# First attention with fp32 probabilities: weighting in four column groups in place of a hi/lo split

## The edit

The probabilities stay fp32: ScalarE takes one exponential per slot, and no engine splits anything. The values are stored as 17 fp32 columns per head (16 features and a one for the sum), not as 33 of fp32r. Each slot has two fp32 matmuls in place of four fp32r ones; the block of 128 keys with number kt writes to partitions 32 * (kt mod 4) and on, so four partial sums arise per head, each in its own column group of TensorE. VectorE copies all 113 rows, eight DMAs gather a head where three did, and the end adds the four parts. The partial sums have a tile of their own, so `x` is kept and not loaded again. VectorE clears banks 6 and 7 once, and the row of the maximum is made in the bank of its own head.

```diff
-        vst = sb("vst", [P, KT, H, 2 * HD + 1], F32R, ph1)
+        vst = sb("vst", [P, KT, H, HD + 1], F32, ph1)
...
-                sp.dma_start(oh[f, h // 8, :], st[0:HD, :]).then_inc(S("o_in"), 16)
-                sp.dma_start(ol[f, h // 8, :], st[HD + 1:2 * HD + 1, :]).then_inc(S("o_in"), 16)
-                sp.dma_start(osum[f, h // 8, :], st[HD:HD + 1, :].unsqueeze(1).broadcast_to([1, HD, T])).then_inc(S("o_in"), 16)
+                for g in range(GROUPS):
+                    st = ostage[32 * g:32 * g + HD + 1, h % 2, :]
+                    sp.dma_start(opart[f, h // 8, g, 0, :], st[0:HD, :]).then_inc(S("o_in"), 16)
+                    sp.dma_start(opart[f, h // 8, g, 1, :], st[HD:HD + 1, :].unsqueeze(1).broadcast_to([1, HD, T]))\
+                        .then_inc(S("o_in"), 16)
...
                 for u in range(2):
-                    for part in (prob_hi, prob_lo):
-                        last = nc.tensor.matmul(bank(6 + par)[0:2 * HD + 1, 0:T],
-                                                vst[:, 2 * j + u, p * 2 + par, :],
-                                                part[:, j % BUFS, u * T:(u + 1) * T],
-                                                start=(j == 0 and u == 0 and part is prob_hi),
-                                                stop=(j == SLOTS - 1 and u == 1 and part is prob_lo))
+                    kt = 2 * j + u
+                    b = 32 * (kt % GROUPS)
+                    last = nc.tensor.matmul(bank(6 + par)[b:b + HD + 1, 0:T], vst[:, kt, p * 2 + par, :],
+                                            prob[:, j % BUFS, u * T:(u + 1) * T],
+                                            start=(kt < GROUPS), stop=(kt >= KT - GROUPS))
                 last.then_inc(S("pv_done"), 1)
...
-                    q, r = divmod(i, 4)
-                    if r < 3:
-                        pe.wait_ge(S("low_pool"), p * 24 + (3 * q + r + 1))
-                    else:
-                        pe.wait_ge(S("low_dve"), p * 8 + (q + 1))
+                    pe.wait_ge(S("exp_done"), 2 * SLOTS * p + i + 3)
                     weigh(p, par, j)
...
-                    if r < 3:
-                        nc.scalar.activation(prob_hi[:, i % BUFS, :], bank(4 + i % 2), ACT.Exp, scale=HD ** -0.5)
                     nc.scalar.activation(prob[:, i % BUFS, :], bank(4 + i % 2), ACT.Exp, scale=HD ** -0.5)\
                         .then_inc(S("exp_done"), 1)
...
-            with pool.Fori(0, PAIRS) as p:
-                for i in range(2 * SLOTS):
-                    q, r = divmod(i, 4)
-                    if r < 3:
-                        pool.wait_ge(S("exp_done"), p * 32 + (i + 3))
-                        b = i % BUFS
-                        nc.gpsimd.tensor_tensor(prob_lo[:, b, :], prob[:, b, :], prob_hi[:, b, :].bitcast(F32),
-                                                ALU.subtract).then_inc(S("low_pool"), 1)
...
-                    if (i + DVE_EARLY) % 4 == 3:
-                        k = i + DVE_EARLY
-                        q = k // 4
-                        dve.wait_ge(S("exp_done"), p * 32 + (k + 3))
-                        b = k % BUFS
-                        nc.vector.tensor_copy(prob_hi[:, b, :], prob[:, b, :]).then_inc(S("high_dve"), 1)
-                        dve.wait_ge(S("high_dve"), p * 8 + (q + 1))
-                        tt(prob_lo[:, b, :], prob[:, b, :], prob_hi[:, b, :].bitcast(F32), ALU.subtract)\
-                            .then_inc(S("low_dve"), 1)
...
-                link(tt(oh[:, m, :], oh[:, m, :], ol[:, m, :], ALU.add))
-                link(nc.vector.reciprocal(osum[:, m, :], osum[:, m, :]))
-                tt(zT[:, m, :], oh[:, m, :], osum[:, m, :], ALU.mult).then_inc(S("aT"), 1)
+                link(tt(opart[:, m, 0:2], opart[:, m, 0:2], opart[:, m, 2:4], ALU.add))
+                link(tt(opart[:, m, 0], opart[:, m, 0], opart[:, m, 1], ALU.add))
+                link(nc.vector.reciprocal(opart[:, m, 0, 1], opart[:, m, 0, 1]))
+                tt(zT[:, m, :], opart[:, m, 0, 0], opart[:, m, 0, 1], ALU.mult).then_inc(S("aT"), 1)
```

More of the change, by code:

```diff
@@ L30 @@
 SLOTS = 16
+GROUPS = 4
+O_ROWS = 32 * (GROUPS - 1) + HD + 1
 CH = M // 512
@@ L132, in perceiver_kernel @@
         loop = ExitStack()
[L133 to L137, removed]
+        prob = sb("prob", [P, BUFS, 512], F32, loop)
         rows = sb("rows", [P, 2, T], F32, loop)
         mrow = rows[:, :, :].bitcast(F32R)
-        ostage = rows[0:2 * HD + 1, :, :]
-        oh, ol, osum = x, zT, z
+        ostage = sb("ostage", [P, 2, T], F32, loop)
+        opart = sb("opart", [P, 2, GROUPS, 2, T], F32, loop)
         loop.close()
@@ L297, in perceiver_kernel @@
         M_AT = 8
-        DVE_EARLY = 1
         WEIGHT_BANK = (3, 6, 7)
@@ L373, in _ @@
                 store_kernel(n)
-            sp.wait_ge(S("kv_low"), 4 + 32)
+            sp.wait_ge(S("kv_low"), 4 + 16)
+            sp.wait_ge(S("kv_high"), 32)
             sp.wait_ge(S("mask_out"), 16)
@@ L406, in gather_head @@
                 f = slice(HD * (h % 8), HD * (h % 8 + 1))
-                st = ostage[:, h % 2, :]
-                sp.dma_start(oh[f, h // 8, :], st[0:HD, :]).then_inc(S("o_in"), 16)
-                sp.dma_start(ol[f, h // 8, :], st[HD + 1:2 * HD + 1, :]).then_inc(S("o_in"), 16)
-                sp.dma_start(osum[f, h // 8, :], st[HD:HD + 1, :].unsqueeze(1).broadcast_to([1, HD, T])).then_inc(S("o_in"), 16)
+                for g in range(GROUPS):
[3 more added lines that the diff above has]
+                        .then_inc(S("o_in"), 16)
             store_kernel(5)
@@ L494, in _ @@
             sp.wait_ge(S("aT"), 2)
-            load(x[:, :, :], A["x"].rearrange("(t p) d -> p t d", p=P), "x_in")
             for n, name in enumerate(("L0_ffn_w_gate", "L0_ffn_w_up")):
@@ L553, in fill_v @@
             def fill_v(n):
-                pe.wait_ge(S("kv_low"), 16 + n + 1)
+                if n < 4:
+                    pe.wait_ge(S("kv_low"), 16 + n + 1)
+                else:
+                    pe.wait_ge(S("kv_high"), 16 + n - 3)
                 for u in range(2):
@@ L598, in max_row @@
                 for t in range(TT):
-                    last = nc.tensor.matmul(bank(7)[96:97, t * P:(t + 1) * P], mx[:, h % 2, t:t + 1], ident[:, :],
+                    last = nc.tensor.matmul(bank(6 + h % 2)[96:97, t * P:(t + 1) * P], mx[:, h % 2, t:t + 1], ident[:, :],
                                             start=True, stop=True)
@@ L629, in pair @@
                         pe.wait_ge(S("mrow_ready"), h + 1)
+                        pe.wait_ge(S("o_staged"), h + 2)
                         max_row(h + 1)
@@ L655, in _ @@
             pe.wait_ge(S("q_lo_ready"), 2)
-            pe.wait_ge(S("kv_low"), 4 + 32)
+            pe.wait_ge(S("kv_low"), 4 + 16)
+            pe.wait_ge(S("kv_high"), 32)
             for h, n in ((0, 8), (1, 5)):
@@ L1160, in _ @@
             nc.gpsimd.memset(eps[:, :], 1e-5).then_inc(S("eps_set"), 1)
-            nc.gpsimd.memset(vst[:, :, :, HD:HD + 1].bitcast(F32), 1.0).then_inc(S("stacks_set"), 1)
+            nc.gpsimd.memset(vst[:, :, :, HD:HD + 1], 1.0).then_inc(S("stacks_set"), 1)
             pool.wait_ge(S("stacks_set"), 1)
@@ L1211, in _ @@
             chunks(7, True)
-            pool.wait_ge(S("K_out"), 17 * 16)
-            with pool.Fori(0, PAIRS) as p:
-                for i in range(2 * SLOTS):
-                    q, r = divmod(i, 4)
-                    if r < 3:
-                        pool.wait_ge(S("exp_done"), p * 32 + (i + 3))
-                        b = i % BUFS
-                        nc.gpsimd.tensor_tensor(prob_lo[:, b, :], prob[:, b, :], prob_hi[:, b, :].bitcast(F32),
-                                                ALU.subtract).then_inc(S("low_pool"), 1)
             pool.wait_ge(S("aT"), 2)
@@ L1281, in _ @@
             nc.vector.sem_inc(S("K_full"), 2)
-            for name, n in (("uv_ready", 1), ("primed", 1), ("sin_ready", 2), ("K_staged", 1), ("K_out", 16), ("o_in", 48)):
+            for name, n in (("uv_ready", 1), ("primed", 1), ("sin_ready", 2), ("K_staged", 1), ("K_out", 16), ("o_in", 128)):
                 nc.vector.sem_inc(S(name), n)
+            for b in (6, 7):
+                last = nc.vector.memset(bank(b)[:, 0:T], 0.0)
+            link(last)
             dve.wait_ge(S("x_in"), 16)
@@ L1353, in _ @@
                                         ALU.subtract).then_inc(S("q_lo_ready"), 1)
[L1355 to L1361, removed]
             bd = lambda v: v.unsqueeze(2).broadcast_to([P, LA, 2 * LA])
@@ L1404, in _ @@
                 for j in range(4):
-                    for m in (2 * j, 2 * j + 1):
-                        low_values(i, m)
                     angles(i, j + 1)
@@ L1423, in keep_max, with split_row @@
                                         negate=True).then_inc(S("m_ready"), 1)
-            def split_row(h):
+            def split_row(h, k):
                 dve.wait_ge(S("mrow_full"), h + 1)
                 dve.wait_ge(S("m_in"), 16 * h)
```

(22 more changed lines are left out.)

## What the kernel has to compute

```python
q = (x @ Wq).reshape(B, N, HEADS, hd).transpose(0, 2, 1, 3)
k = (context @ Wk).reshape(B, M, HEADS, hd).transpose(0, 2, 1, 3)
v = (context @ Wv).reshape(B, M, HEADS, hd).transpose(0, 2, 1, 3)
scores = jnp.einsum('bhid,bhjd->bhij', q, k) * scale
scores = jnp.where(context_mask[:, None, None, :], scores, max_neg)
attn = jax.nn.softmax(scores, axis=-1)
out = jnp.einsum('bhij,bhjd->bhid', attn, v)
...
x = x + _L0_xattn_ref(_layernorm(x, axis=-1), ctx_768, mask_BxS2_bf1, L0_xattn_Wq, L0_xattn_Wk, L0_xattn_Wv, L0_xattn_Wo)
x = x + _L0_attn_ref(_layernorm(x, axis=-1), L0_attn_W_qkv, L0_attn_b_qkv, L0_attn_W_out, L0_attn_b_out)
...
```

## Where the time went without the edit

| What | us |
|---|---|
| median of 3 runs (1174.71 to 1176.8) | 1175.61 |
| span of the profiled execution | 1170.3 |
| TensorE busy, matmuls (4,118 records) | 859.4 |
| VectorE busy (1,574) | 817.5 |
| ScalarE busy (940) | 547.0 |
| GpSimd busy (366) | 501.6 |
| slots of the first attention, first GpSimd subtraction to last weighting | about 265 to 608 |

### One profiled run, no edit

One profiled execution on the slowest core, in us unless ns is written; L12 is line 12 of the kernel. 1 busy time (PEld: TensorE's weight loads), 2 busy tenths in 40 slices (PEclk: granted clock), 3 DMA queues, 4 the chain that ended last, 5 costly groups with the idle time before them and its releaser, 6 DMA issues.

```text
span 1170.3 us, 13408 instructions
## 1 busy us (share of the span) xinstructions
PE 859.4 (73%) x4118; PEld 542.7 (46%) x4118; DVE 817.5 (70%) x1574; ACT 547.0 (47%) x940; POOL 501.6 (43%) x366
## 2 busy tenths in 40 slices
PE   6997940178788788788765924899889539566998
PEld 1233420147566566566642212333236225445997
DVE  2467766969999898898964855199994581425665
ACT  1225654627666576676660122245642521134664
POOL 1014434618777687777772260000530300004886
PEclk9995555559999999999996565555558669787999
DMA  7000056000422422514237003000000002900000
GB/s 173 0 18 2 2 75 78 5 2 5 58 31 35 59 31 34 61 22 90 61 96 224 0 0 110 1 0 1 0 0 1 1 0 110 431 16 1 2 1 10
DMA packets 31560, 54.14 MB, mean 46 GB/s; under 512 B 12144, under 2 KB 26224, under 8 KB 29328
## 3 DMA queue, kind: packets, MB, share of 16 engines
q1 hardware_dynamic: 31504, 53.41, 20.5%
HBM read 38.68 MB, written 1.31 MB: 34 GB/s over the span
## 4 chain that ended last, share of the span: by engine, by line
PE 34%; DVE 20%; POOL 19%; issue 17%; DMA 3%; SPq 3%; ACT 2%; DVEq 0%; POOLq 0%; ACTq 0%
POOL prob_lo L1220 17%; DVE y L1634 5%; PE PS L558 5%; PE PS L891 5%; PE PS L798 4%; PE PS L533 4%; PE PS L716 3%; DVE EB L1676 3%; PE PS L905 3%; PE PS L809 2%; SPq L337 2%; DVE m L1638 2%; POOL prod L1231 2%; DMA y<-K_scratch 1%; DVE zT L1640 1%
## 5 line engine op out<-in xcount | busy, mean ns | idle before, releaser
L1220 POOL TENSOR_TENSOR prob_lo<-prob,prob_hi 128x512 fp32r<-128x512 f32 x192 | 273.1, 1448 | 95.1 <-ACT prob L1003 95.1
L607 PE MATMUL PS<-prob_hi,vst 128*33 128x256 f32 x512 | 137.9, 290 | 50.8 <-DVE prob_lo L1444 47.2
L1416 DVE TENSOR_REDUCE mxp<-PS 128x1 f32<-128x1024 f32 x128 | 154.9, 1218 | 27.0 <-PE PS L583 24.9
L1002 ACT ACTIVATE prob_hi<-PS 128x512 fp32r<-128x512 f32 x192 | 117.1, 610 | 120.9 <-PE PS L591 120.7
L1003 ACT ACTIVATE prob<-PS 128x512 f32<-128x512 f32 x256 | 150.1, 623 | 1.5 <-PE PS L591 1.4
L607 PE MATMUL PS<-prob_lo,vst 128*33 128x256 f32 x512 | 136.4, 288 | 0.0
L809 PE MATMUL PS<-k1T,q 32*128 32x512 f32 x128 | 118.6, 1041 | 10.2 <-ACT Asc L1060 9.7
L591 PE MATMUL PS<-qst,kst 128*128 128x256 f32 x512 | 112.3, 302 | 1.1 <-ACT prob L1003 0.9
L1244 POOL TENSOR_TENSOR AM<-AM,EB 128x4096 f32<-128x4096 f32 x4 | 35.4, 8861 | 173.7 <-ACT EB L1085 173.7
L583 PE MATMUL PS<-kst,qst 128*128 128x512 f32 x256 | 91.2, 444 | 21.1 <-DMA kst<-k_lo 19.6
L1444 DVE TENSOR_TENSOR prob_lo<-prob,prob_hi 128x512 fp32r<-128x512 f32 x64 | 104.2, 1628 | 2.2
(11 more groups left out here) (328 smaller groups left out, 1610.0 us busy)
## 6 DMA issues: line engine op xcount, KB each, us to landing
kst<-k_hi SPq DMA_DIRECT2D x32, 256.0 KB, 8.9
gup<-in_gupT_dram SPq DMA_DIRECT2D x4, 2048.0 KB, 23.3
kst<-k_lo SPq DMA_DIRECT2D x16, 256.0 KB, 8.7
down<-in_downT_dram SPq DMA_DIRECT2D x4, 1024.0 KB, 25.3
ctxn<-in_ctx_dram SPq DMA_DIRECT2D x1, 3072.0 KB, 11.5
ctxT<-in_ctxT_dram SPq DMA_DIRECT2D x4, 512.0 KB, 6.1
ctxT<-in_ctxT_dram SPq DMA_DIRECT2D x1, 2048.0 KB, 12.3
w<-in_L_xattn_W_dram SPq DMA_DIRECT2D x2, 1024.0 KB, 6.0
```

The source lines that it names most:

```text
L607: last = nc.tensor.matmul(bank(6 + par)[0:2 * HD + 1, 0:T], vst[:, 2 * j + u, p * 2 + par, :], part[:, j % BUFS, u * T:(u + 1) * T], start ...
L1002: nc.scalar.activation(prob_hi[:, i % BUFS, :], bank(4 + i % 2), ACT.Exp, scale=HD ** -0.5)
L1220: nc.gpsimd.tensor_tensor(prob_lo[:, b, :], prob[:, b, :], prob_hi[:, b, :].bitcast(F32), ALU.subtract).then_inc(S("low_pool"), 1)
L1416: nc.vector.reduce_max(mxp[:, n, s:s + 1], PS[:, 2 * (s % 2):2 * (s % 2) + 2, :].rearrange("p a b -> p (a b)"), AX).then_inc(S("s_free"), 1)
```

## A guess before measuring

VectorE and GpSimd were taken to pace the attention, with TensorE the limit after the change. A gain of 28 us in eight pairs less 4 us in the tail gave about 24 us net: 1152 us, range 1116 to 1214.

## Timing with the edit

The kernel now needs 1.8% more time.

The changed kernel took 1197.31 us (median of 5 runs, 1192.44 to 1216.02), the kernel before 1175.61 us beside it (1171.56 to 1176.8): a ratio of 1.0185, 95% interval 1.0154 to 1.0216. So it was slower, by about 22 us. The profiled run took 1216.02 us, 40 us over the median of the kernel before.

A forecast was written before the change was run, and what follows sets the result against it.

The forecast's parts named there:

- 0.2 us saved in each of 21 slots of a pair of heads: Attention slots: 1.35 us falls to 1.15 us in the 21 of 32 not held by key transfers, 28 us in eight pairs.
- seven such waits of TensorE: Attention, stacked keys: each pair waits about 2.8 us, 19.6 us in seven waits, so about 11 of 32 slots can't shrink.
- the column groups overlap: Weighting in a slot: two fp32 matmuls overlap imperfectly, 0.55 us together, against 0.86 in turn or 0.43 at once.
- the scores of a slot: Score matmuls in each attention slot: 0.58 us, left from TensorE's 1.05 us per slot after 0.47 us of weighting.
- The rival: Attention slots: column groups don't overlap, a slot takes 1.5 us, the kernel ends near 1210 us; chance of slower 0.32.
- VectorE and GpSimd set the pace: Attention slots before: making low halves sets the pace, VectorE busy 89%, TensorE 78%; without them TensorE becomes the limit.
- The small loss in the tail: End of the attention: eight gather transfers for three and a larger sum lose about 4 us.

## Looking back

### Why the prediction was wrong

The prediction said 1152 us (1116 to 1214): the attention would gain about 28 us, its tail lose 4, and the rest stay. The first series gave 1197.31 us, slower by a ratio of 1.0185. Two things went wrong: time was lost outside the change, and the gain in the attention did not come. That 1197 lies inside the range is luck; the range reached so far up for column groups that work in turn, which is not what happened.

**The main cause of the measured slowdown lies outside the change: TensorE's clock in two sums over the context of a later layer, 240 us after the changed stage.** Their instructions are the same in both kernels. In the profiled run of the changed kernel they ran at a granted clock of 0.50 (1.2 GHz) and took 47.6 and 50.2 us; in that of the kernel before the clock was 0.88 and 0.94, and they took 30.6 and 30.7 us. With the scores behind the first sum, 4.2 us longer, that is 40.7 of the 43.9 us between the spans. With 32 idle bf16 matmuls ahead of each sum, which raise the clock there, and the attention untouched, the changed kernel took 1173.29 us, and the kernel before with the same addition 1175.92 us. So at the full clock the change is worth nothing to 3 us of gain: not 22 us of loss, and not the 24 us of gain that were forecast either.

**A step that failed without being written down: that what isn't touched keeps its time.** One execution of the same program differs from the next by whether none, one or both of the sums get the full clock, about 20 us each. Run again, the changed kernel gave four of 12 runs near 1175 us, six near 1193, two near 1215; the kernel before gave ten of 18 near 1176 and eight from 1191 to 1207; the ratio of that series was 1.0031 (0.9978 to 1.0084). In the first series all five runs of the kernel before fell on the lowest level and none of the changed kernel's, and the difference of 22 us is that of the levels. Whether the change tilts the odds (4 of 17 runs on the lowest level, against 19 of 30) stays open, and with it whether it costs time on average; a shift of the later work by half a microsecond in the kernel before left three of four runs on the lowest level.

**The step of the sum that failed: 0.2 us saved in each of 21 slots of a pair of heads, 28 us in all.** The sum set 1.15 us of TensorE for a changed slot against 1.35 us for a slot before. But 1.35 us is the average of the stage with its waits in it; it is not the pace of VectorE and GpSimd. Away from the long waits the kernel before did a slot in 1.12 us. Its GpSimd subtractions, three for every four slots, and a window over eight slots (busy us of TensorE, its weight loads, VectorE, ScalarE, GpSimd; granted clock):

```profile
489.80 2.66 POOL L1220 TENSOR_TENSOR prob_lo<-prob,prob_hi 128x512 fp32r<-128x512 f32 x2 [0.21 <-ACT prob L1003]
495.17 1.27 POOL L1220 TENSOR_TENSOR prob_lo<-prob,prob_hi 128x512 fp32r<-128x512 f32 x1 [2.71 <-ACT prob L1003]
499.27 4.44 POOL L1220 TENSOR_TENSOR prob_lo<-prob,prob_hi 128x512 fp32r<-128x512 f32 x3 [2.82 <-ACT prob L1003]
503.93 4.26 POOL L1220 TENSOR_TENSOR prob_lo<-prob,prob_hi 128x512 fp32r<-128x512 f32 x3 [0.22 <-ACT prob L1003]
508.41 4.25 POOL L1220 TENSOR_TENSOR prob_lo<-prob,prob_hi 128x512 fp32r<-128x512 f32 x3 [0.22 <-ACT prob L1003]
```

```profile
503.93:512.85 8.92, 8.01 (x57) 6.82 (x56) 8.77 (x9) 7.06 (x15) 8.50 (x6) 1.00 0.00 0
```

From 503.93 to 508.41 us are 4.48 us for four slots. In the window VectorE was busy for 8.77 of 8.92 us and TensorE for 8.01 already. The changed kernel takes 1.20 us for such a slot, so the slots away from the waits became a little slower, not 0.2 us faster.

The rest of a pair's 44.4 us in the kernel before were waits: eight times 4.48 are 35.8 us; the wait for the stacked keys adds 5.0 us (489.80 to 499.27 us, 9.47 us for four slots); the other 3.6 are for the most part two waits of TensorE for a low half from VectorE, 1.85 us each. The wait for the keys was not hidden: in the rows above GpSimd stands idle for 2.71 and 2.82 us around it. (The prediction counted seven such waits of TensorE, 2.8 us each; the trace has six, 3.3 us each.) In the changed kernel a pair takes 46.2 us: 38.5 for 32 slots of 1.20, 1.5 more for the rows of the maximum, and 6.2 for the keys. Of these, 4.0 us are the wait itself (24.1 us in six), and 2.2 are what is left over, in which TensorE resumes at half clock.

A third buffer for the keys, loaded early enough not to be waited for, brought the pair of the changed kernel to 40.0 us and, with the clock of the sums held up, its time from 1173.29 to 1141.41 us. That does not show that the expected gain is there behind the transfer, for the kernel before lost 5.0 us a pair to the same wait. It was not run with a third buffer; by an estimate from its trace (44.4 less 5.0) a pair of it would take 39.4 us, no more than the changed kernel's 40.0.

**That the column groups overlap was right; that the sizes nearly fit is in part luck.** The two fp32 matmuls of a slot were put at 0.55 us and took 0.55, and ten of them in a row took 1.48 us. A slot was put at 1.15 us and took 1.20. But the scores of a slot, put at 0.58 us from TensorE's busy share, are 0.46 us in slots of the kernel before that follow without a gap (1.85 us for two, less 0.46 us of weighting each), and 0.65 us in the changed kernel. So scores and weighting that take turns cost something that was in no term; no run tells why. The rival, that the groups run in turn and the attention itself becomes slower by that, was not what happened.

**That VectorE and GpSimd set the pace and TensorE would take over was right, but not by how much.** From 400 to 500 us VectorE was busy 89% before and 46% after; TensorE went from 78% to 89%. Between the waits TensorE had only a tenth of its time to spare before (8.01 of 8.92 us), and it was given more to do than that.

**The small loss in the tail was right in direction and hardly mattered.** From the last weighting to the projection TensorE waits 11.6 us after and 8.4 before, 3.2 us more where 4 were expected. The slots start 2.2 us earlier in turn (256.06 against 258.25 us for the first scores), as the split of the values is gone. The next layer's keys start at 638.8 and 638.7 us.

### What to carry to other kernels

Before a saving per slot is multiplied, take the slot's pace from a stretch of the trace in which nothing is waited for, and not from the average of the stage: here 1.12 us against 1.35. Waits that stall the whole chain, as that for the keys did in both kernels, belong to no engine's pace, and work taken off an engine does not shorten them. A change that removes such a wait has to be tried on both kernels before its gain is put down to another change. When the time moves and the touched stage doesn't, set the two traces beside each other stage by stage with the granted clock, before looking for a cost in the change. And before a difference of 2% is put down to a change, look whether single runs of one kernel stand on levels, and whether a known stretch (here two sums of 48 to 50 us at half clock and some 31 at the full) is the step between them; holding that stretch's clock up in both kernels gives a clean comparison.

### What the runs showed that was not expected

Fp32 matmuls with 128 moving columns kept TensorE busy for all of 47.6 us at a granted clock of 0.50, in one execution, and got 0.88 for the same instructions in another. Once up, the clock stayed up to the end of the sum. With some 5 us of idle bf16 matmuls ahead of the sums it came up in the profiled runs of both kernels (0.96 over the first sum and these matmuls in the changed one).

After each of the six stalls of TensorE for the keys (24.1 us together, the longest 4.5) the changed kernel's slots went on at half clock. After the one that ended at 449.22 us the two fp32 matmuls of a slot took 1.04 us in place of 0.61 (at 452.50), and at 455.97 us they were back at 0.61.

Matmuls in different column groups overlap in fp32 as those in row groups do: ten of them with 256 moving columns in a row took 1.48 us at the full clock, where one is put at 0.43 us by an estimate from another fp32 matmul of this kernel (1.71 us for 512 columns at half clock).
